# An attention kernel with seven shared PSUM banks and a separate step order for each engine

## The chip, the cores and the metric

The program runs on one core of one Trainium2 chip. The metric is the device time of one execution in microseconds (us). The engines are TensorE (PE in the profile, its weight loads PEld), VectorE (DVE), ScalarE (ACT), GpSimd (POOL) and SyncE (SP), which here only issues DMAs.

## The reference

128 graphs of 128 nodes with 512 features go through two layers, each with a residual and a layer norm.

```
x = layernorm(x + gnn(x, adj))      # alpha = relu(q @ k.T) * (adj != 0), softmax over axis 1
                                    # gnn   = alpha @ (x @ weight)
x = layernorm(x + attn(x, adj))     # 16 heads of 32, mask adj == 0 -> -inf, softmax over keys
                                    # attn = softmax(q k.T / sqrt(32)) v, projected by Wo, with biases
```

## The kernel before, in words

The graphs are handled in 32 groups of four (GB = 4). A float32 operand of a product is held as two float16 parts, a high part (HI) and the rest (LO), and a product is three matmuls per 128-row slice: HI·HI, HI·LO, LO·HI (`split_product`, L326 to L330). A job with a 512-column result is thus 12 matmuls.

The steps of one group, by their names in the code:

- `load` brings x and adj; `x_parts` (ACT high part, DVE low part) and `xT` (a DMA transpose) give x in parts, turned.
- Layer 0: `t` (4 jobs, x times the folded Wq0·Wk0), `alpha` (2 jobs of two graphs each, then relu, mask and softmax on DVE and ACT), `p0` (the normalised weights in parts), `z` (4 jobs of short matmuls), `g` (4 jobs, product with the layer's weight; DVE adds x and takes the mean and variance in L612 to L617, POOL the scale and shift in L680 to L685, ACT applies them as `norm0`, L486).
- `y_parts` (ACT high part L495, POOL low part L689) and `yT` (DMA transpose, L301) give y in parts, turned. A group's first product with it waits for all four `yT` (L395, L403).
- Layer 1: `q`, `k`, `v` (4 jobs each; ACT takes the high part out of PSUM, DVE the low part), `S` (4 steps, one per graph, of 48 short matmuls each, into four banks), `sm` (16 steps: DVE adds the mask, L633), `exp` (16, four ACT instructions each, L511), `P` (16: ACT high L519, DVE low L532), `pT` (DMA transpose, L306), `PV` (16 steps of 12 short matmuls into one bank), `o` (4: DVE, L648), `o_parts` (ACT, POOL), `oT` (DMA transpose, L314), `fin` (4 jobs, product with Wo; DVE L657 to L662, POOL), `norm1` (ACT L490) and the store (L318).

The order of all steps is one list written out by hand, `PASS`, of entries (step, number, age). In pass p every step handles group p minus its age, and each engine walks the same list and issues only its own part of each step. So an engine meets its instructions in that order, whatever is ready, and a step that waits on an engine holds back all behind it there. SP is an engine in this sense too: the DMA transposes of `pT`, `xT`, `yT`, `oT` stand in one queue.

PSUM has eight banks of 512 float32 columns. Three (`fbank`, L251) go round among the jobs `t, alpha, z, g, q, k, v, fin`: a job waits until the one three before it has been read out (L358). Four (`s_bank`) belong to `S`: `S` waits until all four `sm` of the step before are done (L412). One (`pv_bank`) belongs to `PV`. There are two copies of `qk` (by the group's parity) and one `oT`: the transpose of `oT` waits until `fin` of the graph before has been computed (L310 to L313).

Of the kernel before, what the change touches and what calls it, by code (L numbers as in the profile page):

```python
# [73 lines left out]
def graph_layers(nc, x, adj, w0, wq0, wk0, wq, bq, wk, bk, wv, bv, wo, bo, out):  # L95
    groups = x.shape[0] // GB
    steps = schedule(groups)
    job_at = {step: n for n, step in enumerate(s for s in steps if s[0] in FRONT_JOBS)}
# [5 lines left out]
    with ExitStack() as ctx:  # L104
# [167 lines left out]
        def _(sp):  # L272
# [8 lines left out]
            def step(what, k, g):  # L281
                if what == "load":
                    if g:
                        sp.wait_ge(f_free, jobs_done(g - 1, "g", GB - 1))
                    for b in range(GB):
                        sp.dma_start(x_sb[:, b, :], x_d[g][b, :, :]).then_inc(x_loaded, 16)
# [441 lines left out]
```

## Time and profile before

| | |
|---|---|
| median of 3 runs | 2680.67 us (2672.53 to 2683.68) |
| profiled execution, span from first to last instruction | 2680.8 us |
| PE busy, share of the span | 2508.5 us, 94% |
| DVE busy | 2000.7 us, 75% |
| ACT busy | 1984.6 us, 74% |
| POOL busy | 768.8 us, 29% |
| mean granted TensorE clock | 0.976 |

The profile is of one execution; for it the span is the only time on record, and it stands 0.1 us above the median. Busy time is the union of an engine's instructions; matmuls are pipelined, so the step from one start to the next says more than a matmul's own length. In a timeline row the columns are start, length, engine, line, operation, output and input, and count; in brackets stands the idle time of the engine before it and what ended it.

### The profile page before, as it was taken

How to read it: one execution, taken by the hardware profiler on the slowest of the kernel's cores; microseconds unless marked ns; L12 is line 12 of the kernel's file. 1: busy time of each engine (PE TensorE's matmuls, PEld its weight loads, DVE VectorE, ACT ScalarE, POOL GpSimd, SP SyncE). 2: the span in 40 equal slices, each digit the busy share in tenths (PEclk: the TensorE clock that was granted, in tenths of full speed). 3: DMA queues.
4: the chain of work that ended last, by engine and by line, in shares of the span. 5: the costliest groups of instructions: out<-in, count | busy, mean ns of one | idle time of the engine just before them, and what ended most of it. 6: DMA issues, size and time to landing. Idle time of an engine off the chain costs nothing.

```text
span 2680.8 us, 69281 instructions
## 1 busy us (share of the span) xinstructions
PE 2508.5 (94%) x24648; PEld 1332.0 (50%) x24648; DVE 2000.7 (75%) x7124; ACT 1984.6 (74%) x6286; POOL 768.8 (29%) x1416
## 2 busy tenths in 40 slices
PE   6899999999999999999999999999999999999995
PEld 3445555445555545555445555445555445555452
DVE  4577877787777777777777777777777777777775
ACT  3477777777777777777777777777777777777776
POOL 0123331233332233331233322333331233322332
PEclk8999999999999999999999999999999999999997
DMA  4266656666556676656665656675656675656655
GB/s 151 69 122 131 125 106 127 122 138 131 120 107 128 124 137 127 121 105 126 121 136 119 128 107 125 129 135 125 127 107 128 122 138 120 126 103 125 131 96 111
DMA packets 1023114, 326.74 MB, mean 122 GB/s; under 512 B 969904, under 2 KB 986288, under 8 KB 1022768
## 3 DMA queue, kind: packets, MB, share of 16 engines
q1 hardware_dynamic: 1022768, 322.32, 60.5%
q8 instruction: 194, 3.18, 0.5%
q14 instruction: 152, 1.25, 0.2%
HBM read 49.55 MB, written 33.55 MB: 31 GB/s over the span
## 4 chain that ended last, share of the span: by engine, by line
PE 77%; DMA 8%; POOL 5%; ACT 4%; DVE 3%; issue 2%; SPq 1%; ACTq 0%; POOLq 0%; DVEq 0%
PE front L329 69%; PE pv_bank L329 4%; DMA pT<-p_p 4%; DMA oT<-o_p 3%; PE s_bank L418 3%; ACT e L511 2%; POOL y_p L689 2%; POOL ln L683 1%; ACT p_p L519 1%; POOL ln L680 1%; ACT y_sb L486 1%; DMA yT<-y_p 1%; POOL o_p L692 1%; DVE p_p L532 0%; POOL ln L685 0%
## 5 line engine op out<-in xcount | busy, mean ns | idle before, releaser
L511 ACT ACTIVATE e<-sm,nmax 128x128 f32<-128x128 f32 x2048 | 789.9, 388 | 52.8 <-DVE nmax L633 51.1
L633 DVE CUSTOM_DVE_ANT_0 sm<-s_bank,maskb 128x128 f32<-128x128 f32 x2048 | 458.6, 286 | 41.7 <-PE s_bank L418 41.5
L329 PE MATMUL front<-W_O,oT 128*128 128x512 f16 x1536 | 388.1, 407 | 73.0 <-DMA oT<-o_p 73.0
L692 POOL TENSOR_TENSOR o_p<-o_sb,o_p 128x512 f16<-128x512 f32 x128 | 152.2, 1189 | 1006.1 <-ACT o_p L524 1006.1
L532 DVE SCALAR_TENSOR_TENSOR p_p<-e,p_p 128x512 f16<-128x512 f32 x512 | 368.2, 719 | 84.5 <-ACT p_p L519 80.9
L511 ACT ACTIVATION_READ_ACCUMULATOR e<-sm,nmax 128x1 f32 x2048 | 386.1, 189 | 0.0
L329 PE MATMUL front<-yT,W_K 128*128 128x512 f16 x1536 | 352.7, 383 | 17.5 <-DMA yT<-y_p 17.4
L462 ACT ACTIVATE qk<-front,bqk 128x512 f16<-128x512 f32 x256 | 174.1, 685 | 247.5 <-PE front L329 247.1
L329 PE MATMUL front<-xT,W_A 128*128 128x512 f16 x1536 | 344.0, 381 | 9.7 <-DMA xT<-x_p 9.7
L329 PE MATMUL front<-W_V,yT 128*128 128x512 f16 x1536 | 352.3, 379 | 0.0
L329 PE MATMUL front<-yT,W_Q 128*128 128x512 f16 x1536 | 352.3, 379 | 0.0
L621 DVE SCALAR_TENSOR_TENSOR qk<-front,bqk,qk 128x512 f16<-128x512 f32 x256 | 190.3, 748 | 209.7 <-ACT qk L462 209.5
L329 PE MATMUL front<-W,bT 128*128 128x512 f16 x1536 | 341.7, 379 | 3.2 <-DVE bT L532 3.2
L519 ACT ACTIVATE p_p<-e 128x512 f16<-128x512 f32 x512 | 319.6, 624 | 7.2
L701 POOL TENSOR_TENSOR yb<-y_sb,bo_all 128x512 f32<-128x512 f32 x128 | 162.0, 1276 | 504.8 <-DVE z_sb L657 504.8
L329 PEld LDWEIGHTS front<-W_O,oT 128*128 128x128 f16 x1536 | 151.8, 103 | 262.3 <-DMA oT<-o_p 79.3
L532 DVE SCALAR_TENSOR_TENSOR bT<-front,bT 128x512 f16<-128x512 f32 x256 | 176.6, 690 | 103.6 <-ACT bT L460 97.4
L329 PEld LDWEIGHTS front<-yT,W_K 128*128 128x128 f16 x1536 | 148.2, 99 | 200.4 <-DMA yT<-y_p 24.7
L329 PEld LDWEIGHTS pv_bank<-v_p,pT 128*128 128x128 f16 x6144 | 195.7, 96 | 92.3 <-DMA pT<-p_p 36.9
L329 PEld LDWEIGHTS front<-xT,W_A 128*128 128x128 f16 x1536 | 145.7, 98 | 181.9 <-issue 13.0
L329 PEld LDWEIGHTS front<-W,bT 128*128 128x128 f16 x1536 | 147.8, 98 | 176.9 <-DVE bT L532 3.5
L329 PE MATMUL pv_bank<-v_p,pT 128*128 128x32 f16 x6144 | 209.9, 177 | 26.6 <-DMA pT<-p_p 22.8
(90 smaller groups left out, 3245.1 us busy)
## 6 DMA issues: line engine op xcount, KB each, us to landing
x_sb<-in_x SPq DMA_DIRECT2D x128, 256.0 KB, 3.7
out_x<-z_sb SPq DMA_DIRECT2D x128, 256.0 KB, 2.5
adj_i<-in_adj SPq DMA_DIRECT2D x32, 256.0 KB, 5.0
pT<-p_p SPq DMA_TRANSPOSE x512, 3.2
xT<-x_p SPq DMA_TRANSPOSE x128, 2.7
yT<-y_p SPq DMA_TRANSPOSE x128, 2.7
oT<-o_p SPq DMA_TRANSPOSE x128, 3.2
y_sb<-in_L_gnn_wq SPq DMA_DIRECT2D x1, 1024.0 KB, 5.8
```

The lines of the kernel that those rows point to most:

```text
L329: mm = pe.matmul(bank, left(a), right(b), start=(k == 0 and n == 0), stop=(k == of - 1 and n == 2))
L418: mm = pe.matmul(s_bank[r][:, t * P:(t + 1) * P], qk[rows, g % 2, 0, a, t, tok], qk[rows, g % 2, 1, b, t, tok], start=(n == 0), stop=(n == 2))
L462: i = act.activation(dst, src, ACT.Identity, bias=bias, scale=scale)
L486: act.activation(y_sb[:, k, :], y_sb[:, k, :], ACT.Identity, bias=ln0[:, k, 10:11], scale=ln0[:, k, 9:10]).then_inc(y_ready, 1)
L511: act.activation(e1[:, k % 2, h, :], sm[:, count(g, STEPS, k) % SM_BUFS, h, :], ACT.Exp, scale=-1.0, bias=nmax[:, count(g, STEPS, k) % SM_ ...
L519: act.activation(p_p[:, count(g, STEPS, k) % P_BUFS, HI, :], e1[:, k % 2, :, :].rearrange("p h m -> p (h m)"), ACT.Copy, scale=P1_SCALE).t ...
L532: return dve.scalar_tensor_tensor(out=dst, in0=src, scalar=scale, in1=hi, op0=ALU.mult, op1=ALU.subtract)
L621: dve.scalar_tensor_tensor(out=qk[:, g % 2, n, LO, k, :], in0=front_bank(g, what, k)[:, :], scalar=bqk[:, n, k:k + 1], in1=qk[:, g % 2, n, ...
L633: last = dve.tensor_tensor_reduce(out=sm[:, count(g, STEPS, k) % SM_BUFS, h, :], in0=s_bank[quad][:, h * P:(h + 1) * P], in1=maskb[:, n, : ...
L689: pool.tensor_tensor(y_p[:, k, LO, :], y_sb[:, k, :], y_p[:, k, HI, :], ALU.subtract).then_inc(ylo_ready, 1)
L692: pool.tensor_tensor(o_p[:, LO, :], o_sb[:, :], o_p[:, HI, :], ALU.subtract).then_inc(olo_ready, 1)
L701: pool.tensor_tensor(yb[:, k, :], y_sb[:, k, :], bo_all[:, :], ALU.add).then_inc(yb_ready, 1)
```

## The change

Every engine gets its own list of steps (`PE_ORDER`, `ACT_ORDER`, `DVE_ORDER`, `POOL_ORDER`, `SP_ORDER`). The seven banks of `fbank` and `s_bank` become one ring: a dense job takes the next bank, an `S` step the next four. A turn waits until the holder seven turns before has been read out (`ring_free`). Since DVE reads the jobs in an order of its own, what has been freed is counted along DVE's list (`freed`). `oT` gets two buffers, `qk` goes from two copies to one, x is loaded and its buffer freed graph by graph, the reciprocal part of `p0` on DVE is a step of its own (`p0r`), and `adj` is loaded by a step of its own. The work of each step is unchanged.

```diff
-PASS = [
...
-    ("z", 2, 0), ("o_parts", 0, 1), ("residual1", 3, 1), ("pT", 8, 1), ("yT", 0, 0), ("yT", 1, 0), ("z", 3, 0), ("oT", 1, 1), ("P", 6, 1),
...
-    ("yT", 2, 0), ("norm0", 0, 0), ("y_parts", 0, 0), ("g", 2, 0), ("norm0", 1, 0), ("yT", 3, 0), ("norm1", 3, 2),
...
-]
+PE_ORDER = [
+    ("t", 0, 0), ("PV", 11, 2), ("S", 0, 1), ("t", 1, 0), ("t", 2, 0), ("fin", 1, 2), ("t", 3, 0), ("PV", 12, 2),
+    ("S", 1, 1), ("PV", 13, 2), ("PV", 14, 2), ("alpha", 0, 0), ("PV", 15, 2), ("alpha", 1, 0), ("v", 2, 1),
+    ("PV", 0, 1), ("fin", 2, 2), ("PV", 1, 1), ("PV", 2, 1), ("z", 0, 0), ("z", 1, 0), ("z", 2, 0), ("z", 3, 0),
+    ("PV", 3, 1), ("fin", 3, 2), ("g", 0, 0), ("S", 2, 1), ("g", 1, 0), ("g", 2, 0), ("g", 3, 0), ("PV", 4, 1),
+    ("v", 3, 1), ("PV", 5, 1), ("fin", 0, 1), ("S", 3, 1), ("PV", 6, 1), ("PV", 7, 1), ("v", 0, 0), ("v", 1, 0),
+    ("q", 0, 0), ("k", 0, 0), ("q", 1, 0), ("q", 2, 0), ("k", 1, 0), ("q", 3, 0), ("k", 2, 0), ("k", 3, 0),
+    ("PV", 8, 1), ("PV", 9, 1), ("PV", 10, 1),
+]
+ACT_ORDER = [
+    ("exp", 11, 2), ("x_parts", 1, 0), ("P", 10, 2), ("v", 0, 1), ("P", 11, 2), ("q", 0, 1), ("x_parts", 2, 0),
+    ("k", 0, 1), ("x_parts", 3, 0), ("norm1", 3, 3), ("exp", 12, 2), ("o_parts", 1, 2), ("v", 1, 1), ("P", 12, 2),
+    ("exp", 13, 2), ("P", 13, 2), ("exp", 14, 2), ("k", 1, 1), ("q", 1, 1), ("q", 2, 1), ("P", 14, 2), ("exp", 15, 2),
+    ("k", 2, 1), ("q", 3, 1), ("P", 15, 2), ("norm1", 0, 2), ("k", 3, 1), ("t", 0, 0), ("o_parts", 2, 2),
+    ("exp", 0, 1), ("t", 1, 0), ("P", 0, 1), ("exp", 1, 1), ("t", 2, 0), ("P", 1, 1), ("exp", 2, 1), ("t", 3, 0),
+    ("P", 2, 1), ("exp", 3, 1), ("P", 3, 1), ("norm1", 1, 2), ("alpha", 0, 0), ("alpha", 1, 0), ("o_parts", 3, 2),
+    ("p0", 0, 0), ("v", 2, 1), ("p0", 1, 0), ("exp", 4, 1), ("z", 0, 0), ("z", 1, 0), ("z", 2, 0), ("z", 3, 0),
+    ("P", 4, 1), ("exp", 5, 1), ("o_parts", 0, 1), ("P", 5, 1), ("exp", 6, 1), ("exp", 7, 1), ("norm0", 0, 0),
+    ("P", 6, 1), ("y_parts", 0, 0), ("norm1", 2, 2), ("P", 7, 1), ("exp", 8, 1), ("norm0", 1, 0), ("y_parts", 1, 0),
+    ("norm0", 2, 0), ("exp", 9, 1), ("P", 8, 1), ("v", 3, 1), ("y_parts", 2, 0), ("norm0", 3, 0), ("P", 9, 1),
+    ("y_parts", 3, 0), ("exp", 10, 1), ("x_parts", 0, -1),
+]
+DVE_ORDER = [
+    ("mask_size", 0, 1), ("mask", 0, 1), ("q", 2, 1), ("k", 2, 1), ("adj01", 0, 0), ("q", 3, 1), ("k", 3, 1),
+    ("o", 2, 2), ("sm", 0, 1), ("sm", 1, 1), ("t", 0, 0), ("P", 15, 2), ("sm", 2, 1), ("sm", 3, 1), ("t", 1, 0),
+    ("P", 0, 1), ("P", 1, 1), ("fin", 1, 2), ("t", 2, 0), ("t", 3, 0), ("sm", 4, 1), ("P", 2, 1), ("alpha", 0, 0),
+    ("o", 3, 2), ("alpha", 1, 0), ("p0r", 0, 0), ("P", 3, 1), ("p0r", 1, 0), ("sm", 5, 1), ("p0", 0, 0), ("p0", 1, 0),
+    ("sm", 6, 1), ("sm", 7, 1), ("z", 0, 0), ("z", 1, 0), ("z", 2, 0), ("z", 3, 0), ("v", 2, 1), ("o", 0, 1),
+    ("P", 4, 1), ("fin", 2, 2), ("P", 5, 1), ("g", 0, 0), ("fin", 3, 2), ("g", 1, 0), ("sm", 8, 1), ("P", 6, 1),
+    ("sm", 9, 1), ("g", 2, 0), ("P", 7, 1), ("sm", 10, 1), ("g", 3, 0), ("sm", 11, 1), ("P", 8, 1), ("v", 3, 1),
+    ("P", 9, 1), ("sm", 12, 1), ("fin", 0, 1), ("P", 10, 1), ("x_parts", 0, -1), ("sm", 13, 1), ("o", 1, 1),
+    ("P", 11, 1), ("v", 0, 0), ("sm", 14, 1), ("x_parts", 1, -1), ("x_parts", 2, -1), ("sm", 15, 1), ("v", 1, 0),
+    ("q", 0, 0), ("x_parts", 3, -1), ("P", 12, 1), ("k", 0, 0), ("k", 1, 0), ("P", 13, 1), ("P", 14, 1), ("q", 1, 0),
+]
+POOL_ORDER = [
+    ("residual1", 1, 1), ("fin", 1, 2), ("o_parts", 3, 2), ("o_parts", 0, 1), ("residual1", 2, 1), ("g", 0, 0),
+    ("fin", 2, 2), ("residual1", 3, 1), ("g", 1, 0), ("y_parts", 0, 0), ("g", 2, 0), ("y_parts", 1, 0), ("g", 3, 0),
+    ("fin", 3, 2), ("y_parts", 2, 0), ("y_parts", 3, 0), ("fin", 0, 1), ("residual1", 0, 0), ("o_parts", 1, 1),
+    ("o_parts", 2, 1),
+]
+SP_ORDER = [
+    ("load", 3, -1), ("yT", 2, 0), ("yT", 3, 0), ("pT", 8, 1), ("xT", 0, -1), ("pT", 9, 1), ("xT", 1, -1),
+    ("pT", 10, 1), ("pT", 11, 1), ("oT", 1, 1), ("xT", 2, -1), ("xT", 3, -1), ("norm1", 3, 2), ("pT", 12, 1),
+    ("pT", 13, 1), ("pT", 14, 1), ("adjT", 0, -1), ("pT", 15, 1), ("oT", 2, 1), ("norm1", 0, 1), ("pT", 0, 0),
+    ("pT", 1, 0), ("pT", 2, 0), ("pT", 3, 0), ("oT", 3, 1), ("norm1", 1, 1), ("load", 0, -2), ("pT", 4, 0),
+    ("pT", 5, 0), ("oT", 0, 0), ("norm1", 2, 1), ("load", 1, -2), ("pT", 6, 0), ("load", 2, -2), ("adj", 0, -2),
+    ("pT", 7, 0), ("yT", 0, -1), ("yT", 1, -1),
+]
...
+    turn_of = {}
+    holders = []
+    for what, k, g in pe_steps:
+        if what in FRONT_JOBS:
+            turn_of[what, k, g] = len(holders)
+            holders.append((what, k, g))
+        elif what == "S":
+            turn_of[what, k, g] = len(holders)
+            holders += [("sm", QUADS * k + r, g) for r in range(QUADS)]
...
-        qk = sb("qk", [P, 2, 2, 2, KT, TOK], F16)
+        qk = sb("qk", [P, 2, 2, KT, TOK], F16)
...
-        oT = sb("oT", [P, 2, KT, P], F16)
+        oT = sb("oT", [P, OT_BUFS, 2, KT, P], F16)
...
-        fbank = [ps(f"front{i}") for i in range(3)]
-        s_bank = [ps(f"s_bank{i}") for i in range(4)]
+        ring = [ps(f"ring{i}") for i in range(RING)]
...
-                    if k:
-                        sp.wait_ge(f_full, jobs_done(g, "fin", k - 1))
+                    if k >= OT_BUFS:
+                        sp.wait_ge(f_full, jobs_done(g, "fin", k - OT_BUFS))
                     elif g:
-                        sp.wait_ge(f_full, jobs_done(g - 1, "fin", GB - 1))
+                        sp.wait_ge(f_full, jobs_done(g - 1, "fin", GB + k - OT_BUFS))
...
+                def ring_free(turns):
+
+                    for turn in range(turn_of[what, k, g], turn_of[what, k, g] + turns):
+                        if turn >= RING:
+                            held, n, of = holders[turn - RING]
+                            if held == "sm":
+                                pe.wait_ge(sm_ready, count(of, STEPS, n + 1))
+                            else:
+                                pe.wait_ge(f_free, freed(of, held, n))
...
                 def bank_for():
-
-                    wait(pe, f_free, jobs_done(g, what, k) - len(fbank))
+                    ring_free(1)
...
-                    wait(pe, sm_ready, count(g, STEPS, 4 * k))
+                    ring_free(QUADS)
```

## Rows read from the trace of the kernel before

**Rows 1.** The page: busy time of each engine, share of the span, instructions.

```profile
PE 2508.5 (94%) x24648; PEld 1332.0 (50%) x24648; DVE 2000.7 (75%) x7124; ACT 1984.6 (74%) x6286; POOL 768.8 (29%) x1416
```

**Rows 2.** Who waited for whom, PE, 180 to 2600 us: total, times, longest.

```profile
PE front L329 <- DMA oT<-o_p: 63.3, 30, 3.3
PE s_bank L418 <- DVE nmax L633: 17.1, 30, 0.7
PE pv_bank L329 <- DMA pT<-p_p: 8.8, 12, 1.9
PE front L329 <- DMA yT<-y_p: 8.7, 12, 2.0
```

**Rows 3.** PE timeline: the same wait, thirty groups apart.

```profile
163.29 2.76 PE L329 MATMUL front<-W_O,oT 128*128 128x512 f16 x12 [1.79 <-DMA oT<-o_p]
...
2580.53 2.76 PE L329 MATMUL front<-W_O,oT 128*128 128x512 f16 x12 [2.39 <-DMA oT<-o_p]
```

**Rows 4.** PE timeline inside one group.

```profile
1219.13 2.75 PE L329 MATMUL front<-yT,W_Q 128*128 128x512 f16 x12
1221.72 0.46 PE L329 MATMUL pv_bank<-v_p,pT 128*128 128x32 f16 x12
1222.03 2.75 PE L329 MATMUL front<-yT,W_Q 128*128 128x512 f16 x12
...
1253.76 2.84 PE L329 MATMUL front<-bT,xT 128*128 128x128 f16 x48
...
1262.22 0.83 PE L329 MATMUL front<-p,x_p 128*128 128x128 f16 x12
...
1263.96 0.85 PE L418 MATMUL s_bank<-qk 32*128 32x128 f16 x48
```

**Rows 5.** PE timeline: jobs of 12 matmuls after a wait.

```profile
88.67 5.30 PE L329 MATMUL front<-yT,W_K 128*128 128x512 f16 x12 [8.67 <-DMA yT<-y_p]
...
1368.17 5.30 PE L329 MATMUL front<-W_O,oT 128*128 128x512 f16 x12 [2.03 <-DMA oT<-o_p]
...
2417.73 4.44 PE L329 MATMUL front<-W_O,oT 128*128 128x512 f16 x12 [3.14 <-DMA oT<-o_p]
```

**Rows 6.** The chain that ended last, 1280 to 1288 us: start, length, what.

```profile
1281.96 2.07 SPq L301
```

**Rows 7.** Timeline of all engines: ACT and DVE between z and g.

```profile
1267.93 0.40 ACT L511 ACTIVATE e<-sm,nmax 128x128 f32<-128x128 f32 x1
...
1269.60 0.63 ACT L519 ACTIVATE p_p<-e 128x512 f16<-128x512 f32 x1
...
1270.87 0.68 DVE L657 SCALAR_TENSOR_TENSOR z_sb<-front,yb 128x512 f32<-128x512 f32 x1
...
1272.42 0.67 DVE L612 SCALAR_TENSOR_TENSOR y_sb<-front,x_sb 128x512 f32<-128x512 f32 x1
...
1278.50 0.23 DVE L644 RECIPROCAL einv<-esum 128x16 f32<-128x16 f32 x1
```

**Rows 8.** The page, costliest groups: DVE's low parts; busy, mean ns of one, idle before.

```profile
L532 DVE SCALAR_TENSOR_TENSOR p_p<-e,p_p 128x512 f16<-128x512 f32 x512 | 368.2, 719 | 84.5 <-ACT p_p L519 80.9
```

**Rows 9.** Timeline of all engines, from the last g to the last yT of a group.

```profile
1280.74 0.69 DVE L612 SCALAR_TENSOR_TENSOR y_sb<-front,x_sb 128x512 f32<-128x512 f32 x1 [0.44 <-PE front L329]
...
1282.31 0.29 DVE L633 CUSTOM_DVE_ANT_0 sm<-s_bank,maskb 128x128 f32<-128x128 f32 x1
...
1283.12 0.19 POOL L680 TENSOR_SCALAR ln<-ln 128x1 f32<-128x1 f32 x1
...
1283.16 0.29 DVE L633 CUSTOM_DVE_ANT_0 sm<-s_bank,maskb 128x128 f32<-128x128 f32 x1
...
1284.53 0.81 ACT L486 ACTIVATE y_sb<-y_sb,ln 128x512 f32<-128x512 f32 x1 [0.67 <-POOL ln L685]
...
1286.08 1.16 POOL L689 TENSOR_TENSOR y_p<-y_sb,y_p 128x512 f16<-128x512 f32 x1 [0.48 <-ACT y_p L495]
```

**Rows 10.** The page: DMA issues, median us to landing.

```profile
yT<-y_p SPq DMA_TRANSPOSE x128, 2.7
```

More of the change, by code:

```diff
@@ L83, with schedule, numbered @@
 HI_JOBS = ("t", "z", "q", "k", "v")
-def schedule(groups):
-    ages = [age for _, _, age in PASS]
-    return [(what, k, p - age) for p in range(min(ages), groups + max(ages)) for what, k, age in PASS if 0 <= p - age < groups]
+def schedule(order, groups):
+    ages = [age for _, _, age in order]
+    return [(what, k, p - age) for p in range(min(ages), groups + max(ages)) for what, k, age in order if 0 <= p - age < groups]
+def numbered(steps, jobs):
+    return {step: n for n, step in enumerate(s for s in steps if s[0] in jobs)}
 def count(g, per_group, k):
@@ L96, in graph_layers @@
     groups = x.shape[0] // GB
-    steps = schedule(groups)
-    job_at = {step: n for n, step in enumerate(s for s in steps if s[0] in FRONT_JOBS)}
-    hi_at = {step: n for n, step in enumerate(s for s in steps if s[0] in HI_JOBS)}
+    pe_steps, act_steps, dve_steps, pool_steps, sp_steps = (
+        schedule(order, groups) for order in (PE_ORDER, ACT_ORDER, DVE_ORDER, POOL_ORDER, SP_ORDER))
+    job_at = numbered(pe_steps, FRONT_JOBS)
+    hi_at = numbered(act_steps, HI_JOBS)
+    freed_at = numbered(dve_steps, FRONT_JOBS)
+    turn_of = {}
[7 more added lines that the diff above has]
+            holders += [("sm", QUADS * k + r, g) for r in range(QUADS)]
     x_d = x.rearrange("(g b) n d -> g b n d", b=GB)
@@ L150, in graph_layers @@
         nmax = sb("nmax", [P, SM_BUFS, 4])
-        e1 = sb("e1", [P, 2, 4, P])
+        e1 = sb("e1", [P, E_BUFS, 4, P])
         esum = sb("esum", [P, 2, HEADS])
@@ L180, in graph_layers @@
         setup_done = sem("setup_done")
-        x_loaded = sem("x_loaded")
+        x_loaded = [sem(f"x_loaded{b}") for b in range(GB)]
         adj_loaded = sem("adj_loaded")
@@ L235, in wait, with run_steps @@
                 eng.wait_ge(s, value)
-        def run_steps(step):
+        def run_steps(steps, step):
             for what, k, g in steps:
@@ L247, in his_done, with freed, s_bank @@
             return hi_at[(*job, g)] + 1
+        def freed(g, *job):
+            return freed_at[(*job, g)] + 1
         def front_bank(g, *job):
-            return fbank[job_at[(*job, g)] % len(fbank)]
+            return ring[turn_of[(*job, g)] % RING]
+        def s_bank(g, n, r):
+            return ring[(turn_of["S", n, g] + r) % RING]
         def raw(words):
@@ L282, in step @@
                 if what == "load":
[L283 to L286, printed above, removed]
+                    if g >= X_BUFS:
+                        sp.wait_ge(f_free, freed(g - X_BUFS, "g", k))
+                    sp.dma_start(x_sb[:, g % X_BUFS, k, :], x_d[g][k, :, :]).then_inc(x_loaded[k], 16)
+                elif what == "adj":
                     wait(sp, adj01_ready, g)
@@ L318, in step @@
                     sp.dma_start(out_d[g][k, :, :], z_sb[:, k % 2, :]).then_inc(out_stored[k % 2], 16)
-            run_steps(step)
+            run_steps(sp_steps, step)
             for n in range(2):
@@ L434, in step @@
                     for t in range(KT):
-                        mm = split_product(bank[:, :], lambda p: oT[:, p, t, :], lambda p: W_O[:, p, t, :], t, KT)
+                        mm = split_product(bank[:, :], lambda p: oT[:, k % OT_BUFS, p, t, :], lambda p: W_O[:, p, t, :], t, KT)
                     mm.then_inc(f_full, 1)
-            run_steps(step)
+            run_steps(pe_steps, step)
         @block.scalar
@@ L465, in step @@
                 if what == "x_parts":
-                    if k == 0:
-                        act.wait_ge(x_loaded, count(g, 16 * GB, 16 * GB))
-                        if g:
-                            act.wait_ge(f_full, jobs_done(g - 1, "z", KT - 1))
-                    act.activation(x_p[:, k, HI, :], x_sb[:, k, :], ACT.Copy, scale=X_SCALE).then_inc(xhi_ready, 1)
+                    act.wait_ge(x_loaded[k], count(g, 16, 16))
+                    if k == 0 and g:
+                        act.wait_ge(f_full, jobs_done(g - 1, "z", KT - 1))
+                    act.activation(x_p[:, k, HI, :], x_sb[:, g % X_BUFS, k, :], ACT.Copy, scale=X_SCALE).then_inc(xhi_ready, 1)
                 elif what == "t":
@@ L498, in step @@
                     if k == 0:
-                        wait(act, s_full, count(g - 1, GB, 0))
-                    front_hi(qk[:, g % 2, n, HI, k, :], bias=bqk[:, n, k:k + 1])
+                        wait(act, s_full, count(g, GB, 0))
+                    front_hi(qk[:, n, HI, k, :], bias=bqk[:, n, k:k + 1])
                 elif what == "v":
@@ L505, in step @@
                     act.wait_ge(sm_ready, count(g, STEPS, k + 1))
-                    wait(act, plo_ready, count(g, STEPS, k - 1))
+                    wait(act, plo_ready, count(g, STEPS, k + 1 - E_BUFS))
                     if quad == 0:
@@ L510, in step @@
                         head = 4 * h + quad
-                        act.activation(e1[:, k % 2, h, :], sm[:, count(g, STEPS, k) % SM_BUFS, h, :], ACT.Exp, scale=-1.0,
+                        act.activation(e1[:, count(g, STEPS, k) % E_BUFS, h, :], sm[:, count(g, STEPS, k) % SM_BUFS, h, :], ACT.Exp, scale=-1.0,
                                        bias=nmax[:, count(g, STEPS, k) % SM_BUFS, h:h + 1],
@@ L524, in step @@
                     act.activation(o_p[:, HI, :], o_sb[:, :], ACT.Copy).then_inc(ohi_ready, 1)
-            run_steps(step)
+            run_steps(act_steps, step)
         @block.vector
@@ L565, in step @@
                     wait(dve, mask_ready, count(g, GB, 0))
+                    wait(dve, adjT_turned, count(g, 16, 0))
                     dve.tensor_scalar(adj01[:, :, :], adj_i[:, :, :], 0, None, ALU.not_equal).then_inc(adj01_ready, 1)
@@ L581, in step @@
                     dve.tensor_scalar(st0[:, NMAXU, pair], st0[:, NMAX, pair], ALPHA_UNSCALE, None, ALU.mult).then_inc(a_maxu, 1)
-                elif what == "p0":
+                elif what == "p0r":
                     pair = slice(2 * k, 2 * k + 2)
@@ L632, in step @@
                     for h in range(4):
-                        last = dve.tensor_tensor_reduce(out=sm[:, count(g, STEPS, k) % SM_BUFS, h, :], in0=s_bank[quad][:, h * P:(h + 1) * P],
+                        last = dve.tensor_tensor_reduce(out=sm[:, count(g, STEPS, k) % SM_BUFS, h, :], in0=s_bank(g, n, quad)[:, h * P:(h + 1) * P],
                                                         in1=maskb[:, n, :], scale=-SCORE_UNSCALE, scalar=3.0e38, op0=ALU.add, op1=ALU.min,
@@ L662, in step @@
                     dve.bn_aggr(ln1[:, k % 2, 6:8], ln1[:, k % 2, 0:6]).then_inc(var1, 1)
-            run_steps(step)
+            run_steps(dve_steps, step)
         @block.gpsimd
@@ L699, in step @@
                     if g:
-                        pool.wait_ge(f_free, jobs_done(g - 1, "fin", k))
+                        pool.wait_ge(f_free, freed(g - 1, "fin", k))
                     pool.tensor_tensor(yb[:, k, :], y_sb[:, k, :], bo_all[:, :], ALU.add).then_inc(yb_ready, 1)
-            run_steps(step)
+            run_steps(pool_steps, step)
 _INS = ["x", "adj", "L0_gnn_weight", "L0_gnn_wq", "L0_gnn_wk", "L1_gnn_Wq", "L1_gnn_bq", "L1_gnn_Wk", "L1_gnn_bk",
```

47 lines of the change are left out of this document (27 added, 20 removed), and 20 rows, old and new, of the table PASS.

## The prediction

> **What bounds the kernel now.** The page comes first: PE is busy for 94% of the span, DVE and ACT for three quarters [rows 1]. So PE is the engine to watch, and the list of its waits shows what is left to gain. Between 180 and 2600 us it idles 63.3 us for `oT`, 17.1 us for `sm` (the S banks), 8.8 us for `pT`, 8.7 us for `yT`, 97.9 us in all [rows 2]. The timeline gives the period of a group: the same `oT` wait ends at 163.29 and, 30 groups later, at 2580.53, so a group takes 80.57 us, 3.26 us of it idle [rows 3].
>
> What PE needs for a group at full clock comes from one group's timeline, step from start to start [rows 4]. A dense job takes 2.59 us (1219.13 to 1221.72) and there are 24 of them: 62.2. A PV step takes 0.31 us, 16 make 5.0. An S step takes 0.85, four make 3.4; the two alpha jobs 2.8; four z jobs of 0.68 make 2.7. Sum 76.1 us. 80.57 less 76.1 less 3.26 leaves 1.2 us, and that is the clock. After a wait twelve matmuls last up to 5.30 us instead of 2.75: 0.43 us each against 0.216, the lower level (1.2 GHz). A wait of 2.03 us was followed by that, one of 3.14 us by 4.44, one of 8.67 us by 5.30 [rows 5]; waits of 1.79 and 2.39 us cost nothing more [rows 3].
>
> The last view is the chain of waits. It runs into the `oT` wait through SP: the transpose of `oT` stands behind an issue of `yT` that took 2.07 us [rows 6]. And right behind the wait stands the next one. DVE takes up the last `g` job at 1280.74, its y is normalised, split and turned by about 1290 (POOL ends at 1287.24, and `yT` lands 2.7 us after issue [rows 9, 10]), while PE without the `oT` wait would ask for it at about 1287.5. So two chains end there almost together, and the change must shorten both.
>
> **The change, part by part.** (1) Two `oT` buffers and `fin` spread out. `fin` 1 now stands in the next pass behind t2, and `oT` 1 is turned during the q and k jobs. `fin` 0 follows `oT` 0 by some 7 us. I cost this wait at nothing: the 63.3 us go, 2.1 a group.
>
> (2) The ring. A job waits for the seventh turn before it, not the third. I followed the turns through a pass. The tight ones are: S0 after the readout of k3, which must cross ACT and DVE (with q2, k2, adj01 and q3 ahead of it on DVE) while PE has 3.8 us of PV, t0 and PV 11; S2 after `sm` 4 to 7 and `fin` 2. I find 0.2 us lost at S0 and none at S2, in place of 0.57 (17.1 over 30) now: bounds 0 and 1 us a group.
>
> (3) One copy of q and k. The new q0 must not be written before S3 of the group before; PE computes S3 ahead of v0, so nothing is waited for. One copy costs only through S0 above.
>
> (4) The loads graph by graph, `adj` and `p0r`. The same DMAs stand in SP's list in other places; the loads of x wait for `g` k read out, when x is needed 15 us later. Nothing, between -0.1 and +0.3 us a group if a load held up a `pT`; the PV steps have 4 us of lead.
>
> (5) The order around the last `g`. This decides. PE's list has, from z0: four z, PV, fin 3, g0, S2, g1 to g3; that is 2.7 + 0.3 + 2.6 + 2.6 + 0.9 + 7.8 = 16.9 us. Then PV, v3, PV, fin 0, S3, two PV, 7.3 us, and then v0, which needs all of `yT`. So PE asks for it 24.2 us after z0.
>
> DVE's list between the last `p0` (which z0 needs) and the end of the last `g` holds five `sm`, four z, v2, o0, four P, two fin and four g. `sm` takes 0.85 us (1282.31 to 1283.16 [rows 9]); low parts take 0.72 each [rows 8], nine make 6.5; o0 takes 0.23 more than one of them [rows 7], 0.95; a `fin` or a `g` takes 1.55 (1270.87 to 1272.42 [rows 7]), six make 9.3. Sum 4.25 + 6.5 + 0.95 + 9.3 = 21.0 us. I walked it against PE: DVE ends `p0` 0.3 us before z0, waits 0.3 us for the first z, and then is never ahead again. So its last `g` is done at z0 + 21.0, where PE finished computing it at 16.9. Now DVE waits 0.44 us for PE ahead of this `g` [rows 9], 18.5 us after z0 (1262.22 [rows 4]), since fewer `sm` stand ahead of it.
>
> Behind it come POOL's scale and shift, 1.4 us (1283.12 to 1284.53), ACT, POOL 1.16 [rows 9] and the transpose, 2.7 [rows 10]. ACT has a backlog of its own: the first norm0 can start at z0 + 12.2 (DVE's list up to g0 by the same prices 10.8, POOL 1.4), and from there its list has four norm0 and a norm1 (0.81 each [rows 9], 4.05), four y_parts, four P and v3 (0.63 each [rows 7], 5.7) and two exp of 1.67 (1267.93 to 1269.60 [rows 7], 3.3). That is 13.1 us by their lengths; one starts a little before the last one's end, and I take 12.6, so the last y_parts ends at 24.8. POOL to 26.1, `yT` landed at 28.8. PE, ready at 24.2, waits 4.6 us in every group.
>
> (6) The clock. One gap of 4.6 us a group replaces gaps of 2 to 3 and small ones. The nearest rows are 3.14 us (then +1.7, 4.44 for 2.75) and 8.67 us (+2.55) [rows 5]; I take 1.8. Bounds 0 (as after 2.39 us [rows 3]) and 2.6.
>
> **The sum.** A group: 76.1 + 4.6 + 0.2 + 1.8 = 82.7 us against 80.57, +2.1. Thirty periods give +64 us. The first group is one chain of steps in either order, and the tail of 100 us behind the last `oT` wait is bound by the exp and P steps of one group: I cost both at 0, within 8 us. 2680.8 + 64 = 2745 us. The profiled execution stands 0.1 us above the median, so it is the same against that.
>
> **The rivals.** *The plan holds* (faster). If DVE and ACT are not late, the last `yT` is as far behind PE's g3 as in the first group, where PE waited 8.67 us with nothing else to do [rows 5]. Less the 7.3 us of work behind g3 that is 1.4 us, and the clock stays up: 76.1 + 1.4 + 0.2 = 77.7, 2.9 us less, 86 us in all: 2595. Less than half of that, with DVE 1.6 us earlier at `p0` and ACT free, gives a gap of 2.6 and some clock loss: 79.5, 2649. For it: P 3 and `sm` 5, 1.6 us of DVE, stand in my walk ahead of the last `p0` and may fit into waits that I don't see, and DVE and ACT have a quarter of the time free [rows 1]. Against it: the sum of 21.0 us holds however early the rest is, and with those 1.6 us and ACT's 0.4 us given back the gap is still 2.6.
>
> The Trainium skill gives this rival as a rule: in "Perfetto Trace Analysis", Identifying Performance Opportunities, a gap that repeats on the engine that should be full can mean too few SBUF or PSUM buffers. By it the ring and the second `oT` buffer take the gaps away, and the time is the 2595 above. The waits on `oT` and `sm` are of that kind [rows 2]; the `yT` chain behind them is not.
>
> *No change.* The gap comes out at about 3 us with its clock loss of 1.2: 76.1 + 3.1 + 0.2 + 1.2 = 80.6. This is one wait for another, `yT` for `oT`; it needs my walk to be 1.5 us too long. 2680, within 13.
>
> *It does not do what it says.* The ring might bind as the old banks did, at S0 or at v0 to k3: ACT reads v1 in my walk 11 us after it is full, behind exp 12, and k2 needs its bank 4 us later. If ACT is 5 us later than I have it, PE waits there too; each microsecond of it in a group is 30 us. I count it to the slower side, 2745 to 2795.
>
> **How the numbers follow.** My forecast, the `yT` gap of 4 to 6 us, gets 0.62, and with the ring case the slower side gets 0.66: the sum of DVE's steps is firm, but a walk of two hundred steps can be off by 2 us, which is the whole difference. No change (within 0.5%, 13 us, about what a measurement can tell from none) 0.10. Faster 0.24, most of it between 2600 and 2660. The case's own range: gap 3.8 with 1.3 of clock gives 81.4, 2706; gap 6 with 2.6 and 0.5 at S0 gives 85.2, too far; with 5.6, 2.2 and 0.4 it is 84.3, 2793. The range over all cases is 2620 to 2793: below it lies 0.12, above it 0.05.
>
> **What would show it.** In the changed profile: the wait of PE for `oT` is gone in the middle of the program (step 1), the one for `sm` is near zero (step 2), and a wait of PE for `yT` of over 4 us stands ahead of every v0 (step 5). DVE starts the last `g` of a group 2 us or more after PE finished it, at once behind `sm` 10. The first twelve matmuls of v0 take over 4 us (step 6). The period between two v0 starts is near 82.7 us. The forecast is wrong if DVE meets g3 idle, if the `yT` wait is under 3 us, or if PE waits long at a turn of the ring.

## The result, and the profile after

The changed kernel takes 2773.65 us (2773.06 to 2774.29, 4 runs) against 2680.54 us before: a ratio of 1.0341, 95% interval 1.0321 to 1.0360. It is slower by 93 us, where 64 us were forecast. The profiled execution took 2774.29 us with a span of 2772.5.

The list of waits answers to [rows 2]. It is PE's of the changed kernel between 180 and 2690 us: total, times, longest.

```profile
PE ring L363 <- DMA yT<-y_p: 170.7, 30, 6.4
PE pv_bank L363 <- DMA pT<-p_p: 0.3, 1, 0.3
```

The 63.3 us for `oT` and the 17.1 us for `sm` are gone, as the change means them to be. One wait is left, for `yT`, and it is larger than all four were: 5.69 us a group (170.7 over 30) against 3.26.

PE's timeline of the changed kernel, the waits 30 groups apart and one group in the middle (answers to [rows 3 to 5]):

```profile
164.44 8.28 PE L363 MATMUL ring<-W_V,yT 128*128 128x512 f16 x24 [5.20 <-DMA yT<-y_p]
...
1168.69 7.92 PE L363 MATMUL ring<-W_V,yT 128*128 128x512 f16 x24 [5.59 <-DMA yT<-y_p]
...
1223.04 2.84 PE L363 MATMUL ring<-p,x_p 128*128 128x128 f16 x48
...
1232.07 7.94 PE L363 MATMUL ring<-W,bT 128*128 128x512 f16 x36
1239.85 0.46 PE L363 MATMUL pv_bank<-v_p,pT 128*128 128x32 f16 x12
...
1246.51 1.02 PE L363 MATMUL pv_bank<-v_p,pT 128*128 128x32 f16 x24
1252.87 6.80 PE L363 MATMUL ring<-W_V,yT 128*128 128x512 f16 x24 [5.34 <-DMA yT<-y_p]
...
2677.45 7.89 PE L363 MATMUL ring<-W_V,yT 128*128 128x512 f16 x24 [5.59 <-DMA yT<-y_p]
```

Read it so. From 164.44 to 2677.45 are 30 groups, 83.77 us each (80.57 before). The row at 1223.04 is the start of z0 in one group. PE has done everything ahead of v0 at 1247.5, 24.5 us later, and v0 starts at 1252.87. The first 24 matmuls of v0 and v1 take 6.80 or 7.9 us, where 24 at full clock take 5.35 (experiment 4): that is the clock after the gap. 83.77 less 76.1 of work less 5.69 of gap leaves 1.98 us for it.

DVE's timeline of the same group (to set beside [rows 9]), from the last `p0` (four low parts, L574) over `sm`, `P` and `g` to the end of the last `g`:

```profile
1220.59 1.49 DVE L574 SCALAR_TENSOR_TENSOR p<-e,st,p 128x128 f16<-128x128 f32 x4
1222.00 0.28 DVE L677 CUSTOM_DVE_ANT_0 sm<-ring,maskb 128x128 f32<-128x128 f32 x1
...
1230.78 1.61 DVE L574 SCALAR_TENSOR_TENSOR p_p<-e,p_p 128x512 f16<-128x512 f32 x1
1232.31 0.68 DVE L656 SCALAR_TENSOR_TENSOR y_sb<-ring,x_sb 128x512 f32<-128x512 f32 x1
...
1242.35 0.69 DVE L656 SCALAR_TENSOR_TENSOR y_sb<-ring,x_sb 128x512 f32<-128x512 f32 x1
...
1243.79 0.18 DVE L661 BATCH_NORM_AGGREGATE ln<-ln 128x2 f32<-128x6 f32 x1
```

The last `g` starts on DVE at 1242.35, though PE went on to its next job at 1239.85, and no wait stands in the row. It ends at 1243.97, 20.9 us after z0.

ACT's timeline of the same group: the first `norm0` (L528), the third, the fourth, and the last `y_parts` (L537).

```profile
1235.42 0.81 ACT L528 ACTIVATE y_sb<-y_sb,ln 128x512 f32<-128x512 f32 x1 [1.29 <-POOL ln L729]
...
1242.84 0.82 ACT L528 ACTIVATE y_sb<-y_sb,ln 128x512 f32<-128x512 f32 x1 [1.12 <-POOL ln L729]
...
1246.61 0.81 ACT L528 ACTIVATE y_sb<-y_sb,ln 128x512 f32<-128x512 f32 x1
...
1247.84 0.62 ACT L537 ACTIVATE y_p<-y_sb 128x512 f16<-128x512 f32 x1
```

The rest of the way is in the chain that ended last, of the changed kernel, from there to v0: start, length, what.

```profile
1245.24 0.20 POOL ln L729
...
1247.39 1.11 POOL y_p L733
1248.54 1.53 POOL y_p L733
1250.08 2.73 DMA yT<-y_p
1252.87 27.52 PE ring L363 x120
```

POOL has the scale and shift of the last `g` ready at 1245.44, but ACT, with its own backlog, takes it up only at 1246.61. ACT's last `y_parts` ends at 1248.46, 25.4 us after z0. POOL's low part ends at 1250.08, and `yT` lands at 1252.8, 29.8 us after z0.

### The profile page after: what moved, and what is told of

Its sections match the earlier page's. It is cut to its first block, busy times and chain, and to the rows that moved or that the text cites. A ratio compares the mean times of both kernels' runs of the same rounds, so it can differ in the third digit from the quotient of the medians.

```text
span 2772.5 us, 69568 instructions
## 1 busy us (share of the span) xinstructions
PE 2533.2 (91%) x24648; PEld 1346.0 (49%) x24648; DVE 2031.8 (73%) x7124; ACT 1956.6 (71%) x6286; POOL 789.9 (28%) x1416
## 4 chain that ended last, share of the span: by engine, by line
PE 64%; DVE 20%; POOL 6%; DMA 4%; issue 4%; ACT 1%; SPq 0%; DVEq 0%; POOLq 0%; ACTq 0%
PE ring L363 58%; PE pv_bank L363 4%; DVE p_p L574 3%; DMA yT<-y_p 3%; DVE ln L659 3%; POOL y_p L733 3%; DVE sm L677 3%; DVE y_sb L656 3%; DVE bT L574 2%; PE ring L461 2%; DVE ln L704 2%; DVE z_sb L701 2%; POOL ln L727 1%; POOL ln L725 1%; DVE v_p L574 1%
## 5 line engine op out<-in xcount | busy, mean ns | idle before, releaser
L363 PE MATMUL ring<-W_V,yT 128*128 128x512 f16 x1536 | 412.4, 430 | 184.7 <-DMA yT<-y_p 184.7
L574 DVE SCALAR_TENSOR_TENSOR p_p<-e,p_p 128x512 f16<-128x512 f32 x512 | 419.8, 820 | 201.7 <-ACT p_p L561 201.7
L677 DVE CUSTOM_DVE_ANT_0 sm<-ring,maskb 128x128 f32<-128x128 f32 x2048 | 462.9, 284 | 7.1 <-PE ring L461 2.7
L363 PE MATMUL ring<-W_O,oT 128*128 128x512 f16 x1536 | 356.4, 382 | 4.6 <-DMA oT<-o_p 4.6
L363 PE MATMUL ring<-xT,W_A 128*128 128x512 f16 x1536 | 349.2, 381 | 9.7 <-DMA xT<-x_p 9.7
L363 PE MATMUL ring<-yT,W_K 128*128 128x512 f16 x1536 | 347.2, 379 | 0.0
L363 PE MATMUL ring<-yT,W_Q 128*128 128x512 f16 x1536 | 347.2, 379 | 0.0
L363 PE MATMUL ring<-W,bT 128*128 128x512 f16 x1536 | 342.1, 379 | 2.5 <-DVE bT L574 2.5
L505 ACT ACTIVATE qk<-ring,bqk 128x512 f16<-128x512 f32 x256 | 164.6, 680 | 204.0 <-PE ring L363 200.5
L665 DVE SCALAR_TENSOR_TENSOR qk<-ring,bqk,qk 128x512 f16<-128x512 f32 x256 | 185.4, 745 | 59.8 <-ACT qk L505 59.8
L574 DVE SCALAR_TENSOR_TENSOR bT<-ring,bT 128x512 f16<-128x512 f32 x256 | 173.7, 686 | 73.2 <-ACT bT L503 73.2
```

What stands on the lines that cost most here:

```text
L363: mm = pe.matmul(bank, left(a), right(b), start=(k == 0 and n == 0), stop=(k == of - 1 and n == 2))
L505: i = act.activation(dst, src, ACT.Identity, bias=bias, scale=scale)
L574: return dve.scalar_tensor_tensor(out=dst, in0=src, scalar=scale, in1=hi, op0=ALU.mult, op1=ALU.subtract)
L665: dve.scalar_tensor_tensor(out=qk[:, n, LO, k, :], in0=front_bank(g, what, k)[:, :], scalar=bqk[:, n, k:k + 1], in1=qk[:, n, HI, k, :], op ...
L677: last = dve.tensor_tensor_reduce(out=sm[:, count(g, STEPS, k) % SM_BUFS, h, :], in0=s_bank(g, n, quad)[:, h * P:(h + 1) * P], in1=maskb[: ...
```

## The experiments

Each time stands beside runs of the kernel before on the same chip. The theory under test (A) is that the gap is the way of the last `yT`, along DVE's, ACT's and POOL's lists.

**1. DVE's list alone.**

```diff
-    ("sm", 9, 1), ("g", 2, 0), ("P", 7, 1), ("sm", 10, 1), ("g", 3, 0), ("sm", 11, 1), ...
+    ("g", 2, 0), ("P", 7, 1), ("g", 3, 0), ("sm", 9, 1), ("sm", 10, 1), ("sm", 11, 1), ...
```

> Only DVE's list is changed from the changed kernel: sm 9 and sm 10 go behind the last g, which so stands two steps (1.7 us) earlier. The wait for yT is 5.7 us a group now. Theory A (two chains end together at the last y_parts, DVE's and ACT's, which has its own backlog with exp 9, P 8, v 3 and P 9 ahead of it): the wait falls by 0.2 to 0.6 us a group only, the time is 2750 to 2772 us. Rival B (DVE's list alone sets the end): the wait falls by 1.7 us a group, and the time to 2715 to 2725.

Measured: 2779.56 us, ratio 1.0364 (1.0339 to 1.0388). Both missed: there is no gain, and the 6 us above the changed kernel lie within what the two intervals can tell. PE's timeline shows what was overlooked:

```profile
1249.26 2.75 PE L363 MATMUL ring<-W_O,oT 128*128 128x512 f16 x12 [0.86 <-DVE nmax L677]
1258.10 6.83 PE L363 MATMUL ring<-W_V,yT 128*128 128x512 f16 x24 [4.61 <-DMA yT<-y_p]
```

The wait for `yT` fell by about 0.9 us, and `fin` 0 now waits 0.86 us for the bank that `sm` 9 frees. So PE comes later, and `yT` does not land sooner: v0 starts 29.9 us after z0 (1228.24) here and 29.8 in the changed kernel. The ring of seven ties DVE's order to PE's: when a step is put off on DVE, the PE job that takes the bank seven turns later waits. On ACT, `exp` 9 stands ahead of the last `y_parts` and waits for the same `sm` 9; the last `y_parts` ends 0.4 us later than before.

**2. ACT's and POOL's lists alone.**

```diff
-    ("norm0", 2, 0), ("exp", 9, 1), ("P", 8, 1), ("v", 3, 1), ("y_parts", 2, 0), ("norm0", 3, 0), ("P", 9, 1),
-    ("y_parts", 3, 0), ("exp", 10, 1), ...
+    ("norm0", 2, 0), ("y_parts", 2, 0), ("norm0", 3, 0), ("y_parts", 3, 0), ("exp", 9, 1), ("P", 8, 1), ("v", 3, 1),
+    ("P", 9, 1), ("exp", 10, 1), ...
-    ("fin", 3, 2), ("y_parts", 2, 0), ("y_parts", 3, 0), ("fin", 0, 1), ...
+    ("y_parts", 2, 0), ("y_parts", 3, 0), ("fin", 3, 2), ("fin", 0, 1), ...
```

> Only ACT's and POOL's lists are changed from the changed kernel: exp 9, P 8, v 3 and P 9 go behind the last y_parts on ACT, and fin 3 behind it on POOL; DVE's late last g (21 us after z0) stays. Theory A: the last y_parts ends on ACT at z0 + 23.7 instead of 25.4, yT lands at 27.7 instead of 29.8, so the wait falls from 5.7 to 3.5 us a group, and the time to 2690 to 2715 us. Rival B (DVE's list alone sets the end): no change, 2765 to 2775.

Measured: 2758.81 us, ratio 1.0277 (1.0246 to 1.0309). The direction is A's, the size about a fifth of it. The chain that ended last, of this kernel:

```profile
1234.73 1.17 POOL y_p L733
1235.90 0.53 SPq L335
...
1236.47 3.63 DMA yT<-y_p
```

With z0 at 1210.75, POOL ends at z0 + 25.1; the expectation had 24.9 (23.7 and POOL's 1.16). But the last transpose waits 0.5 us for the issue before it and lands after 3.63 us, not 2.73. The transposes now come closer together; that the others hold up the last one's landing is read from this and was not tested. The lanes after DVE are four, not two: ACT, POOL, SP's queue and the DMA.

**3. Both.** The edits of 1 and 2 together.

> Both edits of the two runs before together. Theory A: the last g is done by DVE at z0 + 19.2, yT lands at z0 + 25.8, PE asks at 24.2: the wait is 1.6 us a group and costs no clock, a group takes 77.7 to 78.5 us and the time is 2590 to 2620 us, below the kernel before. Rival C (the gap belongs to the ring or to the single copy of q and k, and only moves): another wait of PE takes its place, and the time stays above 2700.

Measured: 2752.43 us, ratio 1.0264 (1.0240 to 1.0288), no more than experiment 2 within what the intervals can tell, and 130 us above A's range. The gap is 4.1 us a group plus 0.87 at `fin` 0. Rival C fits the time and, with the 0.87 us at the ring, a small part of the cause. With z0 at 1219.59, DVE ended the last `g` at z0 + 20.0, not at the 19.2 that was worked out. The timeline of all engines shows why: the `P` ahead of it took 1.41 us beside an instruction of POOL.

```profile
1236.33 1.16 POOL L733 TENSOR_TENSOR y_p<-y_sb,y_p 128x512 f16<-128x512 f32 x1
...
1236.63 1.41 DVE L574 SCALAR_TENSOR_TENSOR p_p<-e,p_p 128x512 f16<-128x512 f32 x1
```

The chain shows where the rest of the 1.7 us of DVE went:

```profile
1240.45 0.19 POOL ln L724
...
1241.62 0.20 POOL ln L729
1241.85 0.82 ACT y_sb L528
1242.69 0.64 ACT y_p L537
1243.40 1.17 POOL y_p L733
1244.57 0.62 SPq L335
1245.23 3.09 DMA yT<-y_p
```

DVE was done at 1239.6 and POOL took it up at 1240.45, having split y of the graphs before. From the first `g` (1230.58) to its end at 1242.93 POOL works without a break, so here POOL is late too. Then the last issue waits 0.62 us in SP's queue, and the transpose lands after 3.09 us.

**4. The clock alone.** 22 matmuls without use ahead of the wait of v0.

```diff
+                    bank = bank_for()
                     if k == 0:
+                        for _ in range(22):
+                            pe.matmul(bank[:, :], W_V[:, 0, 0, 0:P], W_V[:, 0, 0, :], start=True, stop=True)
                         pe.wait_ge(yT_turned, count(g, 16 * GB, 16 * GB))
-                    bank = bank_for()
```

> The changed kernel with 22 matmuls of 512 columns put into the gap ahead of v0 of each group, into the bank that v0 takes anyway; they add nothing to the result. They fill 4.8 of the 5.7 us. If the second term of the sum (the lower clock after the gap) is as large as I read it, 2.0 us a group, the period falls from 83.8 to 81.8 us and the time to 2710 to 2720 us, with a granted clock of 0.99 or more. If the slow start of v0 has another cause than the idle gap (the yT tile just landed, or loads of the weights), the time stays at 2770 to 2776 us.

Measured: 2714.15 us, ratio 1.0122 (1.0094 to 1.0151), granted clock 0.993 instead of 0.955. PE's timeline:

```profile
1222.11 4.91 PE L448 MATMUL ring<-W_V 128*128 128x512 f16 x22
1227.95 5.35 PE L363 MATMUL ring<-W_V,yT 128*128 128x512 f16 x24 [0.93 <-DMA yT<-y_p]
```

The first 24 matmuls take 5.35 us, the full-clock length. v0 starts 29.9 us after z0 (1198.03), as before, so the chain to `yT` is as it was. 59.5 us over 30 groups is 2.0 us each: the clock term, measured by itself.

**5 and 6. The second oT buffer, taken out of the changed kernel and put into the one before** (there with the one copy of q and k).

```diff
-OT_BUFS = 2
+OT_BUFS = 1
```

In the kernel before:

```diff
-        qk = sb("qk", [P, 2, 2, 2, KT, TOK], F16)
+        qk = sb("qk", [P, 2, 2, KT, TOK], F16)
...
-        oT = sb("oT", [P, 2, KT, P], F16)
+        oT = sb("oT", [P, 2, 2, KT, P], F16)
...
-                    if k:
-                        sp.wait_ge(f_full, jobs_done(g, "fin", k - 1))
+                    if k >= 2:
+                        sp.wait_ge(f_full, jobs_done(g, "fin", k - 2))
```

> The changed kernel with one oT buffer instead of two; nothing else differs. Theory A (in the new order every fin stands far behind its oT): no change, 2768 to 2779 us. Rival D (the second buffer carries the gain at oT): PE waits for oT again, 1 to 2 us a group, 2800 us and more.

> The kernel before with the two buffer parts of the change alone: two oT buffers, and one copy of q and k. Its order and its banks stay. Theory A: the transpose of oT stands behind yT in SP's queue and behind POOL's work, not behind fin, so the buffer changes nothing, and the one copy of q and k costs nothing: 2674 to 2690 us, and PE's wait for oT stays at about 2 us a group. Rival D: the wait for oT shrinks and 30 to 60 us are gained.

Measured: 2788.55 us (1.0398, 1.0371 to 1.0425) and 2665.96 us (0.9938, 0.9914 to 0.9962). Both miss A: without the second buffer the changed kernel is 15 us slower, and with it (and the one copy of q and k) the kernel before is 16 us faster. D's sizes are missed too. The second buffer is worth about half a per cent in the changed kernel; in the kernel before the two edits together are. Without it PE waits for `oT` 7.5 us in all, in 7 groups; the rest of the 15 us was not traced. In the kernel before with both edits PE's three largest waits between 180 and 2600 us are now:

```profile
PE front L329 <- DMA oT<-o_p: 37.7, 30, 2.4
PE front L329 <- DMA yT<-y_p: 25.4, 25, 1.9
PE pv_bank L329 <- DMA pT<-p_p: 19.6, 26, 2.0
```

Of the 63.3 us for `oT` [rows 2] 25.6 are gone, but the wait for `yT` has grown by 16.7 and the one for `pT` by 10.8. PE idles as long as before (99.8 us with the 17.1 for `sm`, against 97.9); what differs is the granted clock of the profiled execution, 0.988 instead of 0.976.

**7. A ring of six.**

```diff
-RING = 7
+RING = 6
```

> The changed kernel with six banks in the ring instead of seven (the seventh is only used at the start). If the ring of seven has slack at all turns (PE waits at none of them now), six cost little: up to 1 us a group, 2770 to 2805 us. If it is tight, the four banks that S takes bind: over 3 us a group, over 2860 us.

Measured: 2911.25 us, ratio 1.0854 (1.0830 to 1.0878), 138 us above the ring of seven. The new order needs all seven; PE waits at three turns in each group:

```profile
PE ring L363 <- DVE v_p L574: 48.9, 27, 1.8
PE ring L363 <- DVE z_sb L701: 42.3, 27, 1.6
PE ring L363 <- DVE nmax L677: 23.5, 28, 1.1
```

**8. The wait for oT taken out of the kernel before by order alone.**

```diff
-    ("norm1", 0, 1), ("fin", 1, 1), ("exp", 13, 1), ("P", 13, 1), ("k", 0, 0), ("q", 0, 0), ("PV", 9, 1), ...
+    ("norm1", 0, 1), ("exp", 13, 1), ("P", 13, 1), ("k", 0, 0), ("q", 0, 0), ("fin", 1, 1), ("PV", 9, 1), ...
```

> The kernel before with one step moved: fin 1 goes behind k 0 and q 0, so the wait for oT is gone as in the changed kernel. Theory A (yT stands right behind oT): PE now waits for yT, 4 to 5.5 us a group, and the time rises to 2720 to 2770 us. Rival E (the wait for oT was the only thing in the way): the time falls by 40 to 65 us, to 2615 to 2640.

Measured: 2781.67 us, ratio 1.0370 (1.0348 to 1.0393), 12 us above A's range. One moved step gives the old kernel the loss of the new one. Its wait for `yT` is 140.4 us in 29 groups, 4.8 each, and PE's timeline shows one of them:

```profile
1245.84 0.85 PE L418 MATMUL s_bank<-qk 32*128 32x128 f16 x48 [0.56 <-DVE nmax L633]
1252.13 5.30 PE L329 MATMUL front<-yT,W_K 128*128 128x512 f16 x12 [5.44 <-DMA yT<-y_p]
```

So the ring, the one copy of q and k and DVE's own list are not needed for it. It is enough that `fin` 1 no longer stands between PE and its first product with `yT`.

**9. The clock in the kernel before.** Eight matmuls without use ahead of the wait of `fin` 1.

```diff
+                    bank = bank_for()
+                    if k == 1:
+                        for _ in range(8):
+                            pe.matmul(bank[:, :], W_V[:, 0, 0, 0:P], W_V[:, 0, 0, :], start=True, stop=True)
                     pe.wait_ge(oT_turned, count(g, 16 * GB, 16 * (k + 1)))
-                    bank = bank_for()
```

> The kernel before with 8 matmuls of 512 columns put ahead of its one wait for oT in each group (fin 1), into the bank that fin 1 takes anyway; they add nothing to the result. They fill 1.7 us of a wait of 2 to 3 us. If the 1.2 us a group that I put down to the clock in the kernel before is the clock, up to 36 us are given back: 2640 to 2665 us, granted clock 0.99 or more. If not, 2675 to 2690.

Measured: 2666.42 us, ratio 0.9948 (0.9928 to 0.9968), clock 0.990. 14 us come back of at most 36, just short of the 2640 to 2665 that was expected. So only 0.5 us of the 1.2 us a group that the prediction put down to the clock in the kernel before is shown to be that.

**10 and 11. v by graph.** The new order has v 0 and v 1 first, and each needs one graph's `yT`. Yet v 0 waits for all four.

```diff
-        yT_turned = sem("yT_turned")
+        yT_turned = [sem(f"yT_turned{b}") for b in range(GB)]
...
                 elif what == "v":
-                    if k == 0:
-                        pe.wait_ge(yT_turned, count(g, 16 * GB, 16 * GB))
+                    pe.wait_ge(yT_turned[k], 16 * (g + 1))
```

> The changed kernel with a semaphore for each graph's yT, so that v 0 to v 3 each wait for their own graph's transpose alone, and q and k still for all four. v 0 and v 1 stand first in the new order and can run while the last two yT are on their way. Theory A (the gap is the wait for the last yT and its clock loss, nothing else): v 0 and v 1 fill 5.2 of the 5.7 us, the clock stays up, a group takes 76.5 to 78.5 us and the time is 2550 to 2615 us, below the kernel before. Rival F (DVE and ACT are full at that pace): another wait takes its place and the time stays above 2660.

> The run before with ACT's and POOL's lists changed as well (exp 9, P 8, v 3 and P 9 behind the last y_parts, fin 3 behind it on POOL). Theory A: the last yT comes 1 us or more earlier and leaves no gap; within 15 us of the run before, on either side. If the gap was not filled there, this one is faster by 20 to 40 us.

Measured: 2557.97 us, ratio 0.9547 (0.9524 to 0.9570), and with the lists of experiment 2 2553.60 us, 0.9533 (0.9508 to 0.9558), the same. Both are 4.5% faster than the kernel before and 7.8% faster than the changed one. PE's timeline of the first:

```profile
1229.62 5.35 PE L363 MATMUL ring<-W_V,yT 128*128 128x512 f16 x24 [0.18 <-DMA yT<-y_p]
1235.51 2.75 PE L363 MATMUL ring<-yT,W_Q 128*128 128x512 f16 x12 [0.53 <-DMA yT<-y_p]
...
1312.51 2.75 PE L363 MATMUL ring<-yT,W_Q 128*128 128x512 f16 x12 [0.99 <-DMA yT<-y_p]
```

v 0 and v 1 lie where the gap was, at full clock, and q 0 follows with a short wait. A group takes about 77 us (1235.51 to 1312.51), against 76.1 of work. Over the 32 groups 216 us are won against the changed kernel: the gap and its clock loss, 7.7 us a group, were nearly all that the new order lacked.

**12. The same in the kernel before**, with the same semaphores, and v 0 and v 1 moved ahead of `fin` 1 in its one list (their old places are not shown).

```diff
-    ("norm1", 0, 1), ("fin", 1, 1), ("exp", 13, 1), ("P", 13, 1), ("k", 0, 0), ...
+    ("norm1", 0, 1), ("v", 0, 0), ("v", 1, 0), ("fin", 1, 1), ("exp", 13, 1), ("P", 13, 1), ("k", 0, 0), ...
```

> The kernel before, with its three front banks, its one list and its one oT, with a semaphore for each graph's yT and v 0 and v 1 of a group moved ahead of fin 1 and k 0. Theory A (in both kernels the gap is the last yT, and it is filled by work that needs only the first ones): PE's waits for oT and yT fall from 2.4 us a group together to under 1, the clock loss goes, and the time is 2565 to 2620 us, near that of the changed kernel with the same edit (2558). Rival G (this needs the ring of seven: with three front banks v 0, v 1, fin 1 and k 0 wait for their readout): PE waits at the banks and the time stays above 2640 us.

Measured: 2816.68 us, ratio 1.0505 (1.0488 to 1.0523). A missed; the time is rival G's. PE's timeline:

```profile
1260.10 5.35 PE L329 MATMUL front<-W_V,yT 128*128 128x512 f16 x24
1265.29 2.75 PE L329 MATMUL front<-W_O,oT 128*128 128x512 f16 x12
1269.88 2.75 PE L329 MATMUL front<-yT,W_K 128*128 128x512 f16 x12 [1.83 <-DVE v_p L533]
```

No wait for `yT` or `oT` is left, but k 0 waits for the bank of v 0, three jobs back, which DVE frees late; two more waits, for the readout of q and for `pT`, follow in each group. Whether the three banks alone do it or the place of v in the one list too was not told apart.

## Why the prediction was right, and where it was off

The side, the place and the mechanism of the forecast held; the time lay in its range and 29 us above its point. By its steps:

1. *oT.* PE's wait for it went from the middle of the program, as said. The prediction named the second buffer and the place of `fin` together. For experiments 5 and 6 I expected that the buffer has no part in it, and that was wrong by 15 and 16 us.
2. *The ring.* 0.2 us a group at S0 was forecast, 0 was found (0.42 us once, in the last group). The seven banks are just enough (experiment 7).
3. *One copy of q and k* shows no wait of its own. It was run only together with the oT buffer (experiment 6), where the two gained.
4. *The loads* nowhere appear among PE's waits.
5. *The order around the last g.* DVE's list was forecast to end the last `g` at z0 + 21.0; it ended at 20.9. That this is so close is partly luck, since errors cancel in it. DVE finished `p0` 1.0 us ahead of z0, not 0.3, but then waited 0.8 us for the first z, not 0.3. One `P` beside POOL's work took 1.61 us, not 0.72, but most of the other low parts follow one another at 0.6 to 0.7 us. Behind it the sizes were low. ACT ended at 25.4 instead of 24.8, POOL at 27.0 instead of 26.1 (24.8 and 1.16 make 26.0), the transpose landed at 29.8 instead of 28.8. The gap is 5.7 us, not 4.6. This is the term that was too small: 1.1 us a group, 33 us in all. About 0.6 us of it is ACT: its first `norm0` began at z0 + 12.4, not 12.2, and from there it took 13.0 us, not 12.6, with a wait of 1.12 us for POOL (1242.84) that the prediction did not have. About 0.4 is POOL's last low part, 1.53 us instead of 1.16. POOL's own backlog hardly counts: `fin` 3's scale and shift stand ahead of the last two low parts, but POOL was free for the last one at 1248.50, 0.04 us after ACT.
6. *The clock.* 1.8 us forecast, 1.98 by the period, 2.0 by experiment 4.

The sum of the terms measured is 76.1 + 5.7 + 2.0 = 83.8 us. 3.2 us over 80.57, 30 times, is 96 us. Ahead of it the first group is 1.2 us longer (164.44 against 163.29), and behind the last such wait the program takes 95.1 us instead of 100.3 (2680.8 less 2580.53). Both are within the 8 us left for them, and the three make the 92 us between the two spans.

Of the rivals, *the plan holds* had the right idea of what the plan is worth: with the gap closed (experiment 10) the time is 2558 us, below the 2595 that I gave it. The rule in the Trainium skill ("Perfetto Trace Analysis", Identifying Performance Opportunities) that a repeating gap can mean too few buffers was half of it here: the waits for `oT` and `sm` went with buffers and order, and a ring of six banks instead of seven brings waits back; but the gap that decides is a chain through DVE, POOL, ACT and the DMA queue, and it grew although the buffers had been added. Experiment 10 closes it with no buffer more.

What my own later walk got wrong is as plain: for experiments 1 to 3 I moved two lists and worked out the gap from those two. Each time another lane (a bank's turn, the DMA, POOL) stood within about 1 us of the one relieved. From 5.7 us of gap I expected 1.6 and got 4.1, with 0.9 elsewhere.

## What to carry to other kernels

When a wait is to be removed, find what stands behind it and walk that chain through every in-order list that it crosses, with each list's own backlog; a list that was on time can be the late one when three steps are put in front. If several engines are late within a microsecond of one another, reordering them may gain little, as in experiments 1 to 3: look instead for what the waiting engine could do with the part that is already there (here one semaphore for each graph, 216 us). And read what a job really needs, not what the first job of its stage waits for.

## What the runs showed of the hardware

The clock costs about a third of what the gap does. In the changed kernel 22 matmuls of no use, put into 5.7 us of idle time, gave back 59.5 us; they ran during time that was lost anyway. In the kernel before, where waits are 2 to 3 us, eight of them gave back 14 us.

DVE's low part of `P` (L574) takes 820 ns in the mean in the changed kernel against 719 [rows 8], by the page's costliest groups:

```profile
L574 DVE SCALAR_TENSOR_TENSOR p_p<-e,p_p 128x512 f16<-128x512 f32 x512 | 419.8, 820 | 201.7 <-ACT p_p L561 201.7
```

The timeline of all engines of the changed kernel shows one of 1.61 us:

```profile
1230.58 1.26 POOL L745 TENSOR_TENSOR yb<-y_sb,bo_all 128x512 f32<-128x512 f32 x1
...
1230.78 1.61 DVE L574 SCALAR_TENSOR_TENSOR p_p<-e,p_p 128x512 f16<-128x512 f32 x1
```

It starts behind the POOL instruction and ends 0.55 us after that one's end at 1231.84. Its usual length is about 0.7 us, so it seems to stand still until POOL is nearly done. The low parts that read PSUM do not lengthen (bT 686 ns, qk 745 ns, as before). The Trainium skill states this in "SBUF — State Buffer", Who interferes with whom: a DVE instruction with two SBUF inputs contends with a GpSimd instruction that reads SBUF. The trace agrees.

A DMA transpose landed 2.73 us after its issue where SP's queue was free for it (the changed kernel), and 3.63 us after where it had waited behind another (experiment 2). That was seen in the chain and not tested by itself.
